# First stage of a fused state-space, attention and feed-forward layer: cosines first, text rows behind chunk 3, chunk 3 left unsummed

**Profiler page.** One profiled execution on the slowest core, in us unless ns is written; L12 is line 12 of the kernel. 1 busy time (PEld: TensorE's weight loads), 2 busy tenths in 40 slices (PEclk: granted clock), 3 DMA queues, 4 the chain that ended last, 5 costly groups with the idle time before them and its releaser, 6 DMA issues.

```text
span 192.0 us, 3668 instructions; the slowest of 8 cores (185.9 to 192.0 us)
## 1 busy us (share of the span) xinstructions
PE 138.7 (72%) x1418; PEld 80.3 (42%) x1418; DVE 131.1 (68%) x260; ACT 126.9 (66%) x257; POOL 61.7 (32%) x68
## 2 busy tenths in 40 slices
PE   0004002858549989869998989999899999899970
PEld 0003001847449957537433434433334444345540
DVE  1899999996315267755386578666897848887730
ACT  2999999994622456697787777875474147688500
POOL 2002099999803004400960000006960422211000
PEclk9999999975555999997999999999999999999999
DMA  6899999102999996043000100000000000000020
GB/s 136 255 306 334 339 321 326 58 3 31 260 276 316 340 360 141 4 114 92 2 4 1 27 6 3 0 1 1 3 0 0 0 3 0 0 0 3 0 109 27
DMA packets 6594, 20.19 MB, mean 105 GB/s; under 512 B 1010, under 2 KB 3570, under 8 KB 4658
## 3 DMA queue, kind: packets, MB, share of 16 engines
q1 hardware_dynamic: 6578, 19.97, 34.1%
HBM read 17.67 MB, written 0.66 MB: 95 GB/s over the span
## 4 chain that ended last, share of the span: by engine, by line
PE 46%; DVE 31%; issue 8%; ACT 7%; POOL 4%; DMA 2%; DVEq 0%; POOLq 0%; ACTq 0%
DVE quantised_weights L1277 6%; PE banks L456 6%; PE banks L525 5%; PE banks L615 4%; DVE work L296 4%; PE banks L581 4%; POOL work L1094 4%; PE banks L559 3%; PE banks L711 3%; PE banks L732 3%; PE banks L503 3%; DMA quantised_weights<-params 2%; PE banks L715 2%; PE banks L584 2%; PE banks L487 2%
## 5 line engine op out<-in xcount | busy, mean ns | idle before, releaser
L1347 DVE TENSOR_REDUCE maxima<-banks 128x2 f32<-128x640 f32 x40 | 31.7, 813 | 7.1 <-PE banks L525 6.7
L957 ACT ACTIVATE raw_weights<-banks 128x320 f32<-128x320 f32 x40 | 16.1, 439 | 9.9 <-PE banks L559 5.8
L1120 POOL TENSOR_SCALAR quantised_weights<-raw_weights,inverse_weight_scales 128x2048 int16<-128x2048 f32 x4 | 10.7, 2686 | 32.4 <-DVE inverse_weight_scales L1267 32.4
L559 PE MATMUL banks<-work 98*128 98x320 bf16 x64 | 18.7, 311 | 2.3 <-ACT work L957 1.6
L957 ACT ACTIVATE work<-banks 128x320 f32<-128x320 f32 x40 | 16.8, 440 | 4.6 <-PE banks L559 2.6
L525 PE MATMUL banks<-work 96*128 96x320 bf16 x80 | 18.1, 308 | 1.5 <-DVE maxima L1347 0.9
L827 ACT ACTIVATE quantised_weights<-raw_weights 128x2048 bf16<-128x2048 f32 x8 | 15.2, 1915 | 0.0
L711 PE MATMUL banks<-quantised_weights,raw_weights 128*128 128x512 bf16 x64 | 14.6, 379 | 0.6 <-DVE work L1454 0.5
L456 PE MATMUL banks<-quantised_weights,attention_weights 128*128 128x128 f32 (+2 forms) x72 | 14.9, 364 | 0.0
L439 PE MATMUL banks<-work 128*32 128x16 f32 x576 | 11.0, 210 | 5.4 <-POOL work L1094 3.2
L418 PE MATMUL banks<-constants 128*128 128x128 f32 x8 | 2.0, 438 | 16.8 <-DVE moments L1211 16.8
(11 more groups left out here) (237 smaller groups left out, 318.9 us busy)
## 6 DMA issues: line engine op xcount, KB each, us to landing
raw_weights<-w_gate SPq DMA_DIRECT2D x4, 1024.0 KB, 13.3
raw_weights<-w_up SPq DMA_DIRECT2D x4, 1024.0 KB, 23.3
raw_weights<-w_down SPq DMA_DIRECT2D x4, 1024.0 KB, 15.4
quantised_weights<-spreads SPq DMA_DIRECT2D x1, 1152.0 KB, 11.2
attention_weights<-wq SPq DMA_DIRECT2D x1, 1024.0 KB, 19.0
attention_weights<-wo SPq DMA_DIRECT2D x1, 1024.0 KB, 21.1
work<-work SPq DMA_DIRECT2D x12, 80.0 KB, 3.8
out<-raw_weights SPq DMA_DIRECT2D x2, 256.0 KB
```

Source lines behind the costliest of these rows:

```text
L559: ins = mm(o, ks[0:KR + 2, g, 128 * (u // 2):128 * (u // 2) + 128], qs[g // 2][0:KR + 2, GRP * (g % 2) + 2 * (u % 2) + h, :], start=True, ...
L957: A(dst, bank[h][:, 0:SEQ], ACT.Exp).then_inc(s_e, 1)
L1120: g.tensor_scalar(q_piece[2][r].bitcast(I16), raw_slot[r], inv[:, 2:3], 1.0, ALU.mult, ALU.mult).then_inc(s_w1[2], 1)
L1347: v.reduce_max(mx[:, 2 * r:2 * r + 2], ps[:, k:k + 2, 0:SEQ], axis=AX.X).then_inc(s_mr, 1)
```

**Starting point.**

| what | value |
|---|---|
| time, median of 3 runs | 192.02 us (191.58 to 192.66) |
| profiled execution: its own time | 193.84 us |
| profiled execution: span of the slowest core (core 0) | 192.0 us |
| spans of the 8 cores | 185.9 to 192.0 us |
| mean granted TensorE clock, core 0 / core 1 | 0.936 / 0.990 |
| busy, share of the span | PE 72%, DVE 68%, ACT 66%, POOL 32% |

**Computes.**

```python
V = exp(dtA[:, :, None] * arange(512))          # 192 x 64 states
K = 2 * einsum('chn,hnl->chl', C, V).real       # 192 rows of 512
h = concatenate([K, txt], axis=1)               # 192 + 128 text rows
h = h + attention(layernorm(h))
h = h + ffn(layernorm(h))    # three ternary weights: round(w / mean|w|)
```

**Patch.** ScalarE makes `cos_half` ahead of `zr` and `zin`, and GpSimd waits for it alone before its cosine product. VectorE normalises the text rows behind chunk 3 and rounds the identity behind the weight scales. Chunk 3 leaves `SUMMED`, so TensorE takes its two factors separately; TensorE transposes the text rows behind its chunk 3 and takes the gate total behind its chunk 5. ScalarE runs its first sum of the up weights ahead of the copies of the text rows.

```diff
-SUMMED = (3, 4, 5, 6)
+SUMMED = (4, 5, 6)
+TEXT_AT = 3
...
                 keep_clock(bank[3], 4)
-                pe.wait_ge(s_xbt, 1)
-                for c in range(FC):
-                    ins = tr(bank[7][:, 128 * c:128 * c + 128], xbt[:, 128 * c:128 * c + 128], ident)
-                ins.then_inc(s_xp, 1)
+
+                def transpose_text():
+                    pe.wait_ge(s_xbt, 1)
+                    for c in range(FC):
+                        ins = tr(bank[7][:, 128 * c:128 * c + 128], xbt[:, 128 * c:128 * c + 128], ident)
+                    ins.then_inc(s_xp, 1)
+
...
-                    if k == CHUNKS - 4:
+                    if k == TEXT_AT:
+                        transpose_text()
+                    if k == CHUNKS - 3:
 
                         pe.wait_ge(s_xT, 1)
                         total(0, 1, bank[TOTALS])
...
+                act.wait_ge(s_wt, 1)
+                A(by_step(cos_half), absolute[:, NP:, :], ACT.Sin, scale=-PART, bias=cst[:, HALFPI:HALFPI + 1]).then_inc(s_ba, 1)
                 A(by_step(zr), absolute[:, 0:NP, :], ACT.Sin, scale=-PART, bias=cst[:, HALFPI:HALFPI + 1])
                 A(by_step(zin), fs[:, 0:NP, :], ACT.Sin, scale=-PART).then_inc(s_ba, 1)
-                act.wait_ge(s_wt, 1)
-                A(by_step(cos_half), absolute[:, NP:, :], ACT.Sin, scale=-PART, bias=cst[:, HALFPI:HALFPI + 1])
...
+                act.wait_ge(s_bd, 2)
+                act.wait_ge(s_a2, 1)
+                abs_sum(1, 0, q_piece[2][3])
                 act.wait_ge(s_xp, 1)
...
-                act.wait_ge(s_bd, 2)
-                abs_sum(1, 0, q_piece[2][3])
...
-                pool.wait_ge(s_g, 1)
                 pool.wait_ge(s_dec, 1)
-                pool.wait_ge(s_ba, 2)
+                pool.wait_ge(s_ba, 1)
                 pool.wait_ge(s_t0, 5)
...
+                pool.wait_ge(s_ba, 3)
                 tt(sinq, sinq, dec_q, ALU.mult).then_inc(s_bd, 1)
...
                 dve.wait_ge(s_dec, 1)
-                dve.wait_ge(s_ba, 1)
+                dve.wait_ge(s_ba, 2)
...
-                dve.wait_ge(s_rs, 1)
-                ts(xbt, TX[:], mv[:, 0, 0:1], rs[:, 0:1], ALU.subtract, ALU.mult).then_inc(s_xbt, 1)
-                v.tensor_copy(identb[:], ident).then_inc(s_ib, 1)
                 dve.wait_ge(s_bd, 2)
...
                     state_factor(tt, k, 1).then_inc(s_sn, 1)
+                    if k == TEXT_AT:
+                        dve.wait_ge(s_rs, 1)
+                        ts(xbt, TX[:], mv[:, 0, 0:1], rs[:, 0:1], ALU.subtract, ALU.mult).then_inc(s_xbt, 1)
 
                 scales(0, 1, bank[TOTALS])
+                v.tensor_copy(identb[:], ident).then_inc(s_ib, 1)
```

**Forecast.** The prediction took GpSimd's sums, fed by VectorE's factors, and TensorE's last 144 matmuls to set the first stage's end. It summed 0.8 us (relay) and 0.8 us (TensorE's stall) to 1.6 us gained: 190.4 us, range 188.2 to 192.6.

**Effect.** Run time went up by 2.9%.

The changed kernel takes 198.79 us (median of 4 runs, 196.44 to 199.16) against 192.34 us before: a ratio of 1.0293, 95% interval 1.0246 to 1.0341. It is slower by about 3%, where 190.4 us were forecast. Some executions run in a slower state of the chip; every ratio here compares the fast executions of two kernels, so it need not be the quotient of their medians. The profiled execution took 196.44 us, the shortest of the four; its cores span 189.5 to 194.6 us.

What follows compares the result with a forecast made beforehand.

Steps and rivals of the forecast that it cites:

- The relay: First stage: VectorE makes factors, GpSimd sums some, TensorE contracts; of 2.5 us moved, 0.8 us gained at GpSimd's last sum.
- The step on TensorE's unnamed wait: TensorE's 4.33 us stall without named releaser moves into the last chunk, nearer the weight transfers' start; counted 0.8 us gain.
- the rival that the forecast named: TensorE's stall grows by some 2 us, meeting the transfers head on, giving 193.2 us; slower was given 0.12.

**Why the prediction was wrong.**

**Main cause: VectorE was taken to run on undisturbed beside GpSimd's earlier products, and it did not.** The forecast let the first factors start at 29.4 us, because GpSimd's tables would be complete at 27.5 us and the state vectors stay where they were. The tables were complete at 27.4 us. But GpSimd's products now ran while VectorE made the state weights from operands in SBUF: one subtraction took 3.21 us instead of 0.36 and one multiplication 3.60 us instead of 0.41, each until the product beside it had ended. The two waits add (3.21 - 0.36) + (3.60 - 0.41) = 6.0 us to the path that sets the end of the stage. The first factors started at 35.09 us, 3.17 us later than before the change instead of 2.5 us sooner. With GpSimd's start tied to VectorE's state weights again, and all else of the change kept, the kernel took 1.0031 (0.9974 to 1.0088) of the time before; the cosine part alone, put into the kernel before, took 1.0266 (1.0180 to 1.0351). So this wait is the cause of the measured loss of 2.9%: without it, what is left is 0.3 to 0.6%, at the edge of what these runs can tell.

That the operands' place decides was shown too: with GpSimd's products as early as in the change, but four temporaries in PSUM, so that no VectorE operation beside the products read two tensors from SBUF, the same operations took 0.36 and 0.41 us while a product ran, and the kernel took 1.0059 (1.0012 to 1.0106) of the time before. The Trainium skill says this on its page "SBUF — State Buffer", section "Who interferes with whom": "A DVE instruction with two SBUF inputs contends with a GpSimd instruction that reads SBUF"; the one that comes second waits for the whole of the other. The trace agrees, with 3.2 and 3.6 us for operations of 0.4.

The hint stood in the profile before. VectorE's normalisation of the text rows had run from 29.39 to 31.05 us, and GpSimd's sine product beside it to 30.77 us. The forecast read 1.66 us as the operation's price; in the changed kernel, behind chunk 3 and with GpSimd idle, it took 0.54 us. The identity's rounding behind it took 1.03 us beside GpSimd's first time factors and 0.21 us with GpSimd idle. So some 1.9 of the 2.5 us that the forecast wanted to move were themselves waits behind GpSimd. Both operations read one tensor from SBUF (the normalisation two columns of one value for each partition besides): two such operands are not the only way into this wait.

**The relay came as forecast once the harmful wait was gone.** The forecast said that of 2.5 us taken from VectorE's path only 0.8 us would reach the last 144 matmuls, since the weight total waits for ScalarE's fourth sum. With GpSimd's products tied to the state weights again, VectorE's total waited 1.31 us for that sum on core 0, and these matmuls started at 45.15 us instead of 45.91 in the mean of the cores, 0.76 us sooner (0.6 us if each core's time counts from one and the same early operation of VectorE, which itself came a little sooner).

**The step on TensorE's unnamed wait had the place right; the gain that it counted did not come with an early relay.** It said that 48 more matmuls would move the wait into the last chunk, which they did, and that it would shrink there by 0.8 us. In the changed kernel it did shrink in the mean of the cores (2.49 us against 3.07), with the longest hardly changed (4.47 us against 4.62), but in a relay that ran 3.7 us later. With GpSimd's products behind the state weights again, so that the relay was as early as forecast, the mean was 3.57 us and the longest 7.65: the latest core then started its projections at 58.17 us instead of 57.15, and the 0.76 us were gone. That is the rival that the forecast named, a wait that grows by some 2 us as it meets the transfers. The wait ends 1.8 to 3.2 us after one packet of about 0.02 MB on the instruction queue, TensorE's next code by all signs (the queue's name, and a wait that stands behind 585 matmuls of this stage in each of these kernels). Where the packet came before the weight transfers, between 44.5 and 45.0 us, there was no wait; where it came among them, between 51.0 and 51.5 us, the wait was 7.65 us. With those transfers held until chunk 7 was done, the wait was 0.77 to 1.46 us on all cores. The Trainium skill's page "Runtime: NRT & Kernel Launch", section "Instruction fetch mechanics", says that code comes in blocks of 16 KiB of 256 instructions and that crossing a block is "mostly hidden". The packet's size agrees, with 0.02 MB; the hiding does not: the waits here reach 7.65 us.

That this shortened the wait did not clearly shorten the kernel: with the products tied back and the transfers held, the ratio was 0.9969 (0.9922 to 1.0016). The first projections started 2.3 us sooner, but from there to the end the cores took 137.2 us instead of 134.4. The chains of waits show the small transfers of the query stack, now beside the later weights (15.24 us on one core), and the delayed up weights themselves (6.98 us on another). With the products tied back, chunk 3 summed again and the transfers as early as before, the wait returned to the transposes (up to 5.12 us) and the kernel took 0.9985 (0.9951 to 1.0019) of the time before. So even without the harmful wait the change would have made no difference that these runs can tell. What stays open is why the code packet comes ahead of the transfers on some cores of one execution and behind them on others: no run shows it, and with the transfers held back it came at 45.5 to 46.5 us everywhere, later than on the two cores that did not wait.

**What to carry to other kernels.**

Before GpSimd's work is moved earlier, look at what VectorE does in that stretch: an operation that reads two tensors from SBUF waited here for all of a GpSimd product beside it, as did a normalisation and a rounding that read one, and the profile books the wait as the operation's own busy time, so compare the length with the same operation elsewhere. Putting one of two operands in PSUM freed it (3.21 to 0.36 us), as did starting the product behind it. A wait of TensorE without a releaser that keeps its place in the instruction count points to its code arriving: adding instructions ahead moved it, and transfers beside it lengthened it (7.65 us at most, against 1.46 without).

**What was not expected of the hardware.**

A tenth of a microsecond decided who waited: the subtraction began 0.12 us behind GpSimd's product and lost 2.85 us. In the kernel before, state vectors made from one SBUF and one PSUM operand ran beside the same products at 0.95 us each, the length that they had alone. A rounding of 128 elements on each partition with one SBUF operand took 1.03 us beside a product and 0.21 us alone.

One packet of some 0.02 MB on the instruction queue cost TensorE up to 7.65 us beside transfers that moved 190 to 283 GB/s on that core, and 0.77 to 1.46 us where no weight transfer ran.
